# Gate-only waits, a later Silu table load and a split last tile in a fused macaron block on eight cores

## The chip, the cores and the metric

The kernel runs on 8 cores of one Trainium2 chip. Each core takes one row of the batch (512 tokens of 128 channels) and all weights; the cores do not talk to each other. The metric is device time in microseconds (us) of the slowest core.

## The reference, cut to what matters

```python
def ffn(x):                                   # applied twice, to a layer-normed x
    gate = fp4_linear(x, w_gate)              # 128 -> 352 channels
    y    = fp4_linear(x, w_up)                # 128 -> 352
    h    = silu(gate) * y
    return fp4_linear(h, w_down)              # 352 -> 128
# fp4_linear: both factors are quantized in blocks of 16 along the summed
# dimension (block maximum / 6, rounded to 0, .5, 1, 1.5, 2, 3, 4, 6), then multiplied

x = L0_attn_x                                 # (8, 512, 128)
x = x + 0.5 * ffn(layernorm(x))
x = x + attention(layernorm(x))               # 16 heads of 8, causal, latent weights
x = x + 0.5 * ffn(layernorm(x))
```

## The kernel before, in words

A core's 512 tokens are four tiles of 128. The program numbers the feed-forward tiles 0 to 7: 0 to 3 belong to the first feed-forward, 4 to 7 to the second, which takes the token tiles in the order in which attention finishes them (1, 0, 3, 2). Each engine has its own instruction list written out by hand. An engine works strictly down its list; between engines, and between dependent VectorE instructions, semaphores count finished steps.

One feed-forward tile goes like this. VectorE quantizes the normed tile (`quantize_x`, steps amax, scale, rec, norm, abs, add, take, back). TensorE transposes it (`x_transposed`, L899). ScalarE copies the transpose from PSUM (`copy_xT`, L370). TensorE multiplies with the gate weights (L905) and then with the up weights (L906), in neighbouring PSUM banks; the second of the two counts up `s_gu`. ScalarE takes Silu of the gate (`silus`, L374), or for tiles 4 and 5, which lie among the softmax exponentials, tanh (`tanhs`, L378). Both wait for `s_gu`. VectorE multiplies with up (`gate_up`, L603; for tiles 4 and 5 `gate_sigmoid` L607 and `up_gate_sigmoid` L611), then quantizes h (`quantize_h`) in the same steps; the magnitude step is ScalarE's (`magnitudes_h`, L357). TensorE transposes the three 128-column pieces of the quantized h (`h_transposed`, L915), ScalarE copies them (`copy_hT`, L382), TensorE sums three products (`downs`, L921), VectorE adds the residual (L616), and SyncE stores the tile (L289).

Tile 7 is the last. Its VectorE steps are already cut into two halves of 11 blocks (176 columns), chains 7 and 8 of `H_CHAINS`; its transposes, its copy and its products are one group each.

Attention's second half lies around tiles 4 and 5. Scores go through `exps` (L409), `values_weighted` (L1018) sums them with the values into PSUM bank 6, `copy_pv` (L415) takes the result out, `y_transposed` (L1031) transposes it, `y_normalize` (L681, L683) divides by the sums, `yn_transposed` (L1036), `copy_yT` (L419) and `project` (L1040) finish the token tile, `attn_residual` (L689) adds it, and the layer norm behind it needs GpSimd for the root (L305). ScalarE's Exp and Tanh use one table; before Silu is used again for tiles 6 and 7, another must be loaded. A one-element Silu into `spare` (L491) brings this about; it stands behind `exps(9)`, the last exponentials.

`keep_warm` (L882) issues matmuls of an identity into a bank that is free, so that TensorE stays busy; ahead of the transposes of h 7 there are 8 of them, and they wait for silu 7.

Of the kernel before, what the change touches and what calls it, by code (L numbers as in the profile page):

```python
# [11 lines left out]
P = 128  # L12
CORES = 8
T, C = 512, 128
QT = T // P
# [3 lines left out]
I = 352  # L19
BLK = 16  # L20
XB, HB = C // BLK, I // BLK
ICH = 3
IPAD = ICH * P
# [67 lines left out]
WARM_H = [16, 0, 0, 0, 0, 0, 4, 8]  # L91
# [6 lines left out]
def macaron_kernel(nc, x, wc_down, wq_up, wkv_up, wc_proj, w_gate_up, w_down, out):  # L98
    fp32, bf16 = mybir.dt.float32, mybir.dt.bfloat16
    ALU, ACT, AX = mybir.AluOpType, mybir.ActivationFunctionType, mybir.AxisListType  # L100

    with ExitStack() as ctx:
        def sb(name, shape, dt=fp32):
            return ctx.enter_context(nc.sbuf_tensor(name, shape, dt))

        def sem(name):
            return ctx.enter_context(nc.semaphore(name))


        ident = sb("ident", [P, P])  # L110
# [4 lines left out]
        wT = sb("wT", [P, 3 * IPAD])  # L115
# [14 lines left out]
        half = sb("minus_half", [P, QT])  # L130
        spare = sb("spare", [P, 1])
# [6 lines left out]
        xqT = sb("xqT", [P, 2 * QT, P])  # L138
        silu, h, hv, hm, ht = (sb(f"h_{n}", [P, 2 * QT, I]) for n in ("silu", "raw", "norm", "mag", "round"))
        h_amax, h_scale, h_rec = (sb(f"h_{n}", [P, 2 * QT * HB]) for n in ("amax", "scale", "rec"))  # L140
        hq = sb("hq", [P, 2 * QT, IPAD])
        hqT = sb("hqT", [P, 2 * QT, IPAD])
# [20 lines left out]
        PS = ctx.enter_context(nc.psum_tensor("PS", [P, 8, 512], fp32))  # L163

        def ffn_bank(n):

            return (0, 2, 4, 6, 0, 2, 6, 4)[n]


        def gate_ps(n):  # L170
            return PS[:, ffn_bank(n), 0:I]

        def hT_ps(n):
            return PS[:, ffn_bank(n), 0:IPAD]

        def up_ps(n):
            return PS[:, ffn_bank(n) + 1, 0:I]

        def xT_ps(n):
            return PS[:, ffn_bank(n) + 1, IPAD:IPAD + P]  # L180

        def down_ps(n):
            return PS[:, ffn_bank(n) + 1, IPAD:IPAD + C]
# [29 lines left out]
        def post(i):  # L213

            return PS[:, 7 if i < QT - 1 else 5, :]
# [7 lines left out]
        s_wq, s_xq, s_hq = sem("w_quantized"), sem("x_quantized"), sem("h_quantized")  # L223
# [2 lines left out]
        s_bn, s_mv, s_var, s_rstd, s_shift = sem("token_stats"), sem("mean_var"), sem("var_eps"), sem("rstd_ready"), sem("shift_ready")  # L226
        s_xn = sem("x_hat_ready")
        s_xTp, s_xT = sem("xqT_psum"), sem("xqT_ready")
        s_gs = sem("gate_times_sigmoid")
        s_gu, s_silu, s_h = sem("gate_up_ready"), sem("silu_ready"), sem("h_ready")  # L230
        s_hTp, s_hT = sem("hqT_psum"), sem("hqT_ready")
        s_down, s_res = sem("down_ready"), sem("ffn_residual")
# [24 lines left out]
        def _(sp):  # L257
# [10 lines left out]
            def load_queries(p):  # L268

                cols = slice(p * PAIR, (p + 1) * PAIR)  # L270
                for a, ready in enumerate((s_q1, s_q2, s_q3)):
                    sp.wait_ge(ready, p + 1)
                    for n, (of, _) in enumerate(TERMS):
                        if of == a:
                            row = TERM0 + n * HD
                            sp.dma_start(Q[row:row + HD, :, cols], q_part[:, a, cols]).then_inc(s_q[p], 16)
# [58 lines left out]
        def _(act):  # L335
# [18 lines left out]
            def magnitudes_h(c):  # L354
                n, a, b = H_CHAINS[c]
                act.wait_ge(s_hs["norm"], c + 1)
                nc.scalar.activation(hm[:, n, a * BLK:b * BLK], hv[:, n, a * BLK:b * BLK], ACT.Abs, scale=MAGIC).then_inc(s_hs["abs"], 1)  # L357
# [10 lines left out]
            def copy_xT(n):  # L368
                act.wait_ge(s_xTp, n + 1)
                nc.scalar.copy(xqT[:, n, :], xT_ps(n)).then_inc(s_xT, 1)  # L370

            def silus(n):
                act.wait_ge(s_gu, n + 1)
                nc.scalar.activation(silu[:, n, :], gate_ps(n), ACT.Silu).then_inc(s_silu, 1)  # L374

            def tanhs(n):
                act.wait_ge(s_gu, n + 1)
                nc.scalar.activation(silu[:, n, :], gate_ps(n), ACT.Tanh, scale=0.5).then_inc(s_silu, 1)  # L378

            def copy_hT(n):  # L380
                act.wait_ge(s_hTp, n + 1)
                nc.scalar.copy(hqT[:, n, :], hT_ps(n)).then_inc(s_hT, 1)  # L382
# [20 lines left out]
            def exps(u, some=range(HG)):  # L403
                if u >= PR_SLOTS and some[0] == 0:
                    act.wait_ge(s_pv, u - PR_SLOTS + 1)
                for hg in some:
                    at = u * HG + hg
                    act.wait_ge(s_st, at + 1)
                    nc.scalar.activation(PR[:, u % PR_SLOTS, hg, :], PS[:, st_bank(at), :], ACT.Exp, scale=SCALE).then_inc(s_exp, 1)  # L409
# [7 lines left out]
            def copy_yT(i):  # L417
                act.wait_ge(s_yTp, i + 1)
                nc.scalar.copy(ynT[:, i, :], post(i)[:, 0:P]).then_inc(s_yT, 1)  # L419
# [20 lines left out]
            copy_xT(1)  # L440
            magnitudes_w(1, slice(2 * IPAD, 3 * IPAD))
            silus(0)
            silus(1)
            copy_xT(2)
            copy_xT(3)
            copy_down()
            silus(2)
            magnitudes_h(0)
            magnitudes_h(1)
# [29 lines left out]
            copy_xT(4)  # L479
            exps(7, range(2))  # L480
            tanhs(4)
            exps(7, range(2, HG))
            copy_pv(2)
# [4 lines left out]
            copy_yT(2)  # L488
            exps(8, range(2, HG))
            exps(9)  # L490
            nc.scalar.activation(spare[:, :], half[:, 0:1], ACT.Silu)  # L491

            magnitudes_h(5)
            copy_pv(3)
            copy_hT(4)
            copy_hT(5)
            copy_yT(3)
            copy_xT(6)
            silus(6)
            copy_xT(7)  # L500
# [2 lines left out]
            copy_hT(6)  # L503
            magnitudes_h(7)
            magnitudes_h(8)
            copy_hT(7)

        @block.vector
        def _(dve):
# [89 lines left out]
            def gate_up(c):  # L599
                n, a, b = H_CHAINS[c]  # L600
                cols = slice(a * BLK, b * BLK)
                dve.wait_ge(s_silu, n + 1)
                nc.vector.tensor_tensor(h[:, n, cols], up_ps(n)[:, cols], silu[:, n, cols], ALU.mult).then_inc(s_h, 1)  # L603

# [2 lines left out]
                nc.vector.scalar_tensor_tensor(h[:, n, :], silu[:, n, :], 1.0, gate_ps(n), ALU.add, ALU.mult).then_inc(s_gs, 1)  # L607

            def up_gate_sigmoid(n):
                dve.wait_ge(s_gs, n - QT + 1)  # L610
                nc.vector.scalar_tensor_tensor(h[:, n, :], h[:, n, :], 0.5, up_ps(n), ALU.mult, ALU.mult).then_inc(s_h, 1)  # L611

# [83 lines left out]
            def side_by_side(*chains):  # L696

                for n in range(max(len(steps) for _, _, steps in chains)):
                    for of, chain, steps in chains:
                        if n < len(steps):  # L700
                            (quantize_x if of == "x" else quantize_h)(steps[n], chain)
# [161 lines left out]
        def _(pe):  # L863
# [15 lines left out]
            def keep_warm(bank, times):  # L879

                for _ in range(times):
                    nc.tensor.matmul(PS[:, bank, :].rearrange("p (n c) -> p n c", c=P), ident_bf[:, :],  # L882
                                     ident_bf[:, :].unsqueeze(1).to_broadcast([P, 4, P]), start=True, stop=True)
# [17 lines left out]
            def gates(n):  # L901
                if n == 0:
                    pe.wait_ge(s_wT, 1)
                pe.wait_ge(s_xT, n + 1)
                nc.tensor.matmul(gate_ps(n), xqT[:, n, :], wT[:, 0:I], start=True, stop=True)  # L905
                nc.tensor.matmul(up_ps(n), xqT[:, n, :], wT[:, I:2 * I], start=True, stop=True).then_inc(s_gu, 1)  # L906

            def h_transposed(n):
                pe.wait_ge(s_silu, n + 1)
                if n == 0:  # L910
                    pe.wait_ge(s_wT, 2)
                keep_warm(ffn_bank(n), WARM_H[n])
                pe.wait_ge(s_hq, 1 + max(c for c, chain in enumerate(H_CHAINS) if chain[0] == n))
                for c in range(ICH):
                    last = nc.tensor.transpose(hT_ps(n)[:, c * P:(c + 1) * P], hq[:, n, c * P:(c + 1) * P], ident[:, :])  # L915
                last.then_inc(s_hTp, 1)

            def downs(n):
                pe.wait_ge(s_hT, n + 1)
                for c in range(ICH):  # L920
                    last = nc.tensor.matmul(down_ps(n), hqT[:, n, c * P:(c + 1) * P], wT[:, 2 * IPAD + c * P:2 * IPAD + (c + 1) * P],  # L921
                                            start=(c == 0), stop=(c == ICH - 1))
                last.then_inc(s_down, 1)
# [231 lines left out]
            gates(7)  # L1155
            h_transposed(6)
            downs(6)
            h_transposed(7)
            downs(7)


def build_program():
    nc = bass.Bass("TRN2", target_bir_lowering=False)
    fp32 = mybir.dt.float32
    shapes = {"x": (T, C), "wc_down": (C, LAT), "wq_up": (LAT, HEADS * HD), "wkv_up": (LAT, 2 * HD), "wc_proj": (C, C),
              "w_gate_up": (2 * I, C), "w_down": (C, I)}
    ins = [nc.dram_tensor(name, shape, fp32, kind="ExternalInput").ap() for name, shape in shapes.items()]
    out = nc.dram_tensor("out", (T, C), fp32, kind="ExternalOutput").ap()
    macaron_kernel(nc, *ins, out)
    return nc  # L1170
# [14 lines left out]
```

## Time and profile before

| | us |
|---|---|
| median of 3 runs (lowest, highest) | 128.44 (128.03, 130.07) |
| the profiled execution, device time | 128.37 |
| its span, slowest core (core 7) | 126.8 |
| spans of the other cores | 124.2 to 125.7 |
| busy: TensorE, VectorE, ScalarE, GpSimd | 98.2, 89.7, 50.7, 13.2 |
| share of the chain that ended last: TensorE, VectorE, ScalarE, "issue" | 49%, 16%, 11%, 13% |

The span runs from the first to the last instruction that core 7 recorded. The device time of the same execution is 1.57 us longer; that part lies around the span. "Issue" is time in the chain in which an engine waited for nothing that the profile shows; small pieces of it (0.02 to 0.15 us) stand at every hand-over between engines. Times of rows below are us from the span's start on core 7. A matmul of 32-bit numbers is recorded as two instructions. The records of instructions on one engine overlap a little, since the next one starts before the last one's result is written.

### The profile page before, as it was taken

The page shows a single profiled execution, that of the slowest core. Times are in us where ns is not written, and L with a number is a line of the kernel's source. Part 1 is how long each engine was busy: PE and PEld are TensorE (multiplying, and loading weights), DVE is VectorE, ACT ScalarE, POOL GpSimd, SP SyncE. Part 2 cuts the span into 40 slices and gives each one's busy share as a digit, 9 for nine tenths or more (in the row PEclk, how much of TensorE's full clock was granted, in tenths as well). Part 3 has the DMA queues.
Part 4 walks back from the last instruction along what each step waited for, and adds up shares of the span by engine and source line. Part 5 has one row for each costly group of instructions (what it writes and reads, how often), then busy time and mean ns, then how long its engine had stood idle before and what let it go on. Part 6 is the DMA issues. An engine that isn't in the chain of part 4 may idle for free.

```text
span 126.8 us, 2147 instructions; the slowest of 8 cores (124.2 to 126.8 us)
## 1 busy us (share of the span) xinstructions
PE 98.2 (77%) x564; PEld 50.6 (40%) x564; DVE 89.7 (71%) x245; ACT 50.7 (40%) x109; POOL 13.2 (10%) x26
## 2 busy tenths in 40 slices
PE   0591798779897879877699987797898876897572
PEld 0130454444636534443254435342334223643332
DVE  5088985869984814687888756787766968686850
ACT  4006352332505313600095632656876893013320
POOL 6309800000020020000000000010100020100000
PEclk9999658999999999999999999999999999999998
DMA  0998000000000262630000000000000000000000
GB/s 20 250 193 157 7 3 0 0 0 0 3 0 5 53 53 52 60 33 6 2 2 0 0 6 1 0 0 1 4 5 0 3 0 0 21 26 0 3 20 21
DMA packets 5371, 3.20 MB, mean 25 GB/s; under 512 B 752, under 2 KB 5360, under 8 KB 5360
## 3 DMA queue, kind: packets, MB, share of 16 engines
q1 hardware_dynamic: 4832, 2.81, 12.8%
q10 hardware_dynamic: 528, 0.26, 0.7%
q8 instruction: 5, 0.08, 0.2%
q14 instruction: 6, 0.05, 0.2%
HBM read 0.94 MB, written 0.26 MB: 9 GB/s over the span
## 4 chain that ended last, share of the span: by engine, by line
PE 49%; DVE 16%; issue 13%; ACT 11%; DMA 6%; SPq 1%; POOL 1%; DVEq 1%; ACTq 0%; POOLq 0%
PE PS L882 11%; DVE nmax L669 5%; PE PS L1018 5%; PE PS L905 4%; PE PS L1002 4%; DMA w_raw<-w_gate_up 4%; PE PS L906 3%; PE PS L1006 3%; PE PS L981 3%; PE PS L921 3%; ACT PR L409 2%; DMA Q<-n_part 2%; DVE h_round L558 2%; PE PS L975 2%; ACT hqT L382 2%
## 5 line engine op out<-in xcount | busy, mean ns | idle before, releaser
L882 PE MATMUL PS<-ident_bf 128*128 128x512 bf16 x110 | 31.4, 428 | 5.4 <-POOL ident_bf L318 4.6
L409 ACT ACTIVATE PR<-PS 128x512 f32<-128x512 f32 x40 | 21.7, 597 | 18.8 <-PE PS L1002 16.0
L669 DVE TENSOR_REDUCE nmax<-PS 128x2 f32<-128x1024 f32 (+3 forms) x22 | 24.5, 1125 | 6.7 <-PE PS L981 3.6
L882 PEld LDWEIGHTS PS<-ident_bf 128*128 128x128 bf16 x110 | 11.3, 106 | 18.4 <-issue 10.4
L305 POOL TENSOR_TENSOR rstd<-var,minus_half 128x1 f32<-128x1 f32 (+2 forms) x7 | 5.0, 709 | 95.5 <-DVE var L528 95.5
L1018 PE MATMUL PS<-PR,V 128*32 128x512 f32 x80 | 10.5, 604 | 0.0
L981 PE MATMUL PS<-K,Q 112*128 112x384 bf16 (+1 forms) x32 | 8.8, 297 | 0.0
L1002 PE MATMUL PS<-Q,K 114*128 114x512 bf16 x24 | 7.6, 378 | 1.3 <-DMA Q<-n_part 0.8
L905 PE MATMUL PS<-wT,xqT 128*128 128x352 f32 x16 | 6.4, 483 | 2.1 <-ACT xqT L370 2.0
L921 PE MATMUL PS<-wT,hqT 128*128 128x128 f32 x48 | 6.5, 281 | 1.8 <-ACT hqT L382 1.8
L979 PE MATMUL PS<-later_keys,ident_bf 128*128 128x128 bf16 x32 | 7.0, 220 | 0.6 <-DVE nmax L669 0.5
L382 ACT COPY hqT<-PS 128x384 f32<-128x384 f32 x8 | 3.7, 480 | 9.1 <-PE PS L915 9.1
L980 PE MATMUL PS<-K,Q 112*128 112x128 bf16 x32 | 7.0, 220 | 0.0
L921 PEld LDWEIGHTS PS<-wT,hqT 128*128 128x128 f32 x48 | 5.7, 191 | 2.4 <-issue 2.4
L1006 PE MATMUL PS<-Q,K 114*128 114x256 bf16 x32 | 5.6, 272 | 1.3 <-ACT PR L409 0.9
L975 PE MATMUL PS<-later_keys,ident_bf 128*128 128x512 bf16 x12 | 4.5, 378 | 2.4 <-DVE nmax L669 2.1
L906 PE MATMUL PS<-wT,xqT 128*128 128x352 f32 x16 | 6.0, 459 | 0.0
L915 PE MATMUL PS<-ident,hq 128*128 128x128 f32 x24 | 3.9, 281 | 2.2 <-DVE hq L560 2.0
L558 DVE SCALAR_TENSOR_TENSOR h_round<-h_mag,h_norm 128x352 f32<-128x352 f32 (+1 forms) x9 | 4.1, 480 | 1.7 <-ACT h_mag L357 1.7
L370 ACT COPY xqT<-PS 128x128 f32<-128x128 f32 x8 | 1.9, 269 | 7.5 <-PE PS L899 7.5
L357 ACT ACTIVATE h_mag<-h_norm 128x352 f32<-128x352 f32 (+1 forms) x9 | 3.9, 461 | 1.9 <-DVE h_norm L553 1.8
L977 PE MATMUL PS<-K,Q 112*128 112x256 bf16 (+1 forms) x32 | 4.6, 245 | 0.0
(127 smaller groups left out, 154.3 us busy)
## 6 DMA issues: line engine op xcount, KB each, us to landing
Q<-mask_row SPq DMA_DIRECT2D x1, 1024.0 KB, 8.5
Q<-q_part SPq DMA_DIRECT2D x12, 64.0 KB
w_raw<-w_gate_up SPq DMA_DIRECT2D x1, 320.0 KB, 4.5
X<-x ACTq DMA_DIRECT2D x1, 256.0 KB, 5.2
out<-X SPq DMA_DIRECT2D x4, 64.0 KB, 1.6
w_raw<-w_down SPq DMA_DIRECT2D x1, 176.0 KB, 5.1
Q<-n_part SPq DMA_DIRECT2D x8, 4.0 KB, 1.9
wproj<-wc_proj SPq DMA_DIRECT2D x1, 64.0 KB, 4.1
```

The source lines that it names most:

```text
L409: nc.scalar.activation(PR[:, u % PR_SLOTS, hg, :], PS[:, st_bank(at), :], ACT.Exp, scale=SCALE).then_inc(s_exp, 1)
L669: nc.vector.tensor_reduce(to, scores, AX.X, ALU.max, negate=True).then_inc(s_smr, 1)
L882: nc.tensor.matmul(PS[:, bank, :].rearrange("p (n c) -> p n c", c=P), ident_bf[:, :], ident_bf[:, :].unsqueeze(1).to_broadcast([P, 4, P]), ...
L905: nc.tensor.matmul(gate_ps(n), xqT[:, n, :], wT[:, 0:I], start=True, stop=True)
L906: nc.tensor.matmul(up_ps(n), xqT[:, n, :], wT[:, I:2 * I], start=True, stop=True).then_inc(s_gu, 1)
L921: last = nc.tensor.matmul(down_ps(n), hqT[:, n, c * P:(c + 1) * P], wT[:, 2 * IPAD + c * P:2 * IPAD + (c + 1) * P], start=(c == 0), stop=( ...
L975: nc.tensor.matmul(PS[:, bank + n // each_bank, 0:each_bank * keys].rearrange("p (h s) -> p h s", h=each_bank), ident_bf[:, :], masks, sta ...
L979: nc.tensor.matmul(to[:, qt * P:keys], ident_bf[:, :], later[:, P:PAIR], start=True, stop=False)
L981: last = nc.tensor.matmul(to[:, 0:qt * P], queries, K[0:MAX0, 0, 0:qt * P], start=True, stop=True)
L1002: last = nc.tensor.matmul(bank, K[0:KALL, 0, keys], queries, start=True, stop=True)
L1006: last = nc.tensor.matmul(bank[:, :, half_q], K[0:KALL, 1 + upper, keys], queries[:, :, half_q], start=True, stop=True)
L1018: last = nc.tensor.matmul(PV[32 * hg:32 * hg + 32, :], V[:, kt, :], PR[:, u % PR_SLOTS, hg, :], start=(kt == 0), stop=(kt == qt))
```

## The change: what it does

Three things change.

1. The gate matmul (L905) counts up a new semaphore `s_g`, and `silus` and `tanhs` wait for it in place of `s_gu`. VectorE's `gate_up` and `up_gate_sigmoid`, which read the up product, now wait for `s_gu` themselves, ahead of their old wait.
2. The one-element Silu moves on ScalarE from behind `exps(9)` to behind `copy_yT(3)`.
3. For tile 7 the transposes of h are two groups: piece 0 (columns 0 to 127), which waits for the first half of the quantized h and goes to bank 4, and pieces 1 and 2, which wait for the second half and go to bank 3. ScalarE copies 128 and then 256 columns. The first of the three down products waits for the first copy, the second for the second.

```diff
+        last_hT_ps = PS[:, 3, P:IPAD]
...
             def silus(n):
-                act.wait_ge(s_gu, n + 1)
+                act.wait_ge(s_g, n + 1)
                 nc.scalar.activation(silu[:, n, :], gate_ps(n), ACT.Silu).then_inc(s_silu, 1)
 
             def tanhs(n):
-                act.wait_ge(s_gu, n + 1)
+                act.wait_ge(s_g, n + 1)
...
             exps(9)
-            nc.scalar.activation(spare[:, :], half[:, 0:1], ACT.Silu)
 
             magnitudes_h(5)
             copy_pv(3)
             copy_hT(4)
             copy_hT(5)
             copy_yT(3)
+            nc.scalar.activation(spare[:, :], half[:, 0:1], ACT.Silu)
             copy_xT(6)
...
             magnitudes_h(8)
-            copy_hT(7)
+            act.wait_ge(s_hTp, 2 * QT)
+            nc.scalar.copy(hqT[:, 2 * QT - 1, 0:P], hT_ps(2 * QT - 1)[:, 0:P]).then_inc(s_hT, 1)
+            act.wait_ge(s_hTp, 2 * QT + 1)
+            nc.scalar.copy(hqT[:, 2 * QT - 1, P:IPAD], last_hT_ps).then_inc(s_hT, 1)
...
             def gate_up(c):
+                dve.wait_ge(s_gu, n + 1)
                 dve.wait_ge(s_silu, n + 1)
...
             def up_gate_sigmoid(n):
+                dve.wait_ge(s_gu, n + 1)
                 dve.wait_ge(s_gs, n - QT + 1)
...
-                nc.tensor.matmul(gate_ps(n), xqT[:, n, :], wT[:, 0:I], start=True, stop=True)
+                nc.tensor.matmul(gate_ps(n), xqT[:, n, :], wT[:, 0:I], start=True, stop=True).then_inc(s_g, 1)
                 nc.tensor.matmul(up_ps(n), xqT[:, n, :], wT[:, I:2 * I], start=True, stop=True).then_inc(s_gu, 1)
...
-            h_transposed(7)
-            downs(7)
+            last = 2 * QT - 1
+            pe.wait_ge(s_silu, last + 1)
+            keep_warm(ffn_bank(last), WARM_H[last])
+            pe.wait_ge(s_hq, last + 1)
+            nc.tensor.transpose(hT_ps(last)[:, 0:P], hq[:, last, 0:P], ident[:, :]).then_inc(s_hTp, 1)
+            pe.wait_ge(s_hq, last + 2)
+            for c in range(1, ICH):
+                part = nc.tensor.transpose(last_hT_ps[:, (c - 1) * P:c * P], hq[:, last, c * P:(c + 1) * P], ident[:, :])
+            part.then_inc(s_hTp, 1)
+            for c in range(ICH):
+                if c < 2:
+                    pe.wait_ge(s_hT, last + 1 + c)
+                part = nc.tensor.matmul(down_ps(last), hqT[:, last, c * P:(c + 1) * P], wT[:, 2 * IPAD + c * P:2 * IPAD + (c + 1) * P],
+                                        start=(c == 0), stop=(c == ICH - 1))
+            part.then_inc(s_down, 1)
```

ScalarE's list from the last exponentials to the Silu of tile 6, before (L409 exps, L491 the one-element Silu, L357 magnitudes of h 5, L415 the values' sum of the last attention tile, L382 the transposed h of tiles 4 and 5, L419 the transposed y, L370 the transposed x of tile 6, L374 Silu):

```order
L409 ACTIVATE PR<-PS 128x512 [waits scores_ready] x3
L491 ACTIVATE spare<-minus_half 128x1
L357 ACTIVATE h_mag<-h_norm 128x352 [waits h_norm_done]
L415 COPY pvS<-PS 128x512 [waits pv_group_done,y_psum]
L382 COPY hqT<-PS 128x384 [waits hqT_psum] x2
L419 COPY ynT<-PS 128x128 [waits yT_psum]
L370 COPY xqT<-PS 128x128 [waits xqT_psum]
L374 ACTIVATE h_silu<-PS 128x352 [waits gate_up_ready]
```

The same stretch with the change:

```order
L411 ACTIVATE PR<-PS 128x512 [waits scores_ready] x3
L359 ACTIVATE h_mag<-h_norm 128x352 [waits h_norm_done]
L417 COPY pvS<-PS 128x512 [waits pv_group_done,y_psum]
L384 COPY hqT<-PS 128x384 [waits hqT_psum] x2
L421 COPY ynT<-PS 128x128 [waits yT_psum]
L499 ACTIVATE spare<-minus_half 128x1
L372 COPY xqT<-PS 128x128 [waits xqT_psum]
L376 ACTIVATE h_silu<-PS 128x352 [waits gate_ready]
```

The one-element Silu, and the table load that goes with it, moved past five instructions, and the Silu of tile 6 waits for the gate alone. TensorE's list at the end, before (L906 the up product of tile 7, L882 keep_warm, L915 transposes, L921 down products of tiles 6 and 7):

```order
L882 MATMUL PS<-ident_bf 128x512 [waits silu_ready]
L882 MATMUL PS<-ident_bf 128x512 x7
L915 MATMUL PS<-ident,hq 128x128 [waits h_quantized]
L915 MATMUL PS<-ident,hq 128x128 x2
L921 MATMUL PS<-wT,hqT 128x128 [waits hqT_ready]
L921 MATMUL PS<-wT,hqT 128x128 x2
L102 UNCONDITIONAL_BRANCH
```

and with the change:

```order
L889 MATMUL PS<-ident_bf 128x512 [waits silu_ready]
L889 MATMUL PS<-ident_bf 128x512 x7
L1169 MATMUL PS<-ident,hq 128x128 [waits h_quantized]
L1172 MATMUL PS<-ident,hq 128x128 [waits h_quantized]
L1172 MATMUL PS<-ident,hq 128x128
L1177 MATMUL PS<-wT,hqT 128x128 [waits hqT_ready] x2
L1177 MATMUL PS<-wT,hqT 128x128
L102 UNCONDITIONAL_BRANCH
```

The count of instructions is the same; one of three transposes and one of three products have a wait of their own, and the 8 keep_warm matmuls still stand ahead of all of them.

## Rows read from the trace of the kernel before

**Rows 1.** The page, TensorE's granted clock in 40 slices, in tenths.
```profile
PEclk9999658999999999999999999999999999999998
```

**Rows 2.** The timeline of ScalarE, table load and after: start, duration, then [idle before <-releaser].
```profile
102.31 1.28 ACT L491 ACT_TABLE_LOAD   x1
103.71 0.48 ACT L357 ACTIVATE h_mag<-h_norm 128x352 f32<-128x352 f32 x1
104.10 0.57 ACT L415 COPY pvS<-PS 128x512 f32<-128x512 f32 x1
107.25 0.27 ACT L419 COPY ynT<-PS 128x128 f32<-128x128 f32 x1
110.31 0.27 ACT L370 COPY xqT<-PS 128x128 f32<-128x128 f32 x1 [2.79 <-PE PS L899]
```

**Rows 3.** The timeline of TensorE and VectorE in the same stretch.
```profile
101.52 1.98 PE L1018 MATMUL PS<-PR,V 128*32 128x512 f32 x16
104.91 0.63 PE L1031 MATMUL PS<-ident,pvS 128*128 128x128 f32 x4 [0.94 <-ACT pvS L415]
...
103.25 0.34 DVE L589 TENSOR_SCALAR x_hat<-X,mv,rstd 128x128 f32<-128x128 f32 x1 [0.50 <-POOL rstd L305]
104.29 0.53 DVE L558 SCALAR_TENSOR_TENSOR h_round<-h_mag,h_norm 128x352 f32<-128x352 f32 x1 [0.70 <-ACT h_mag L357]
106.11 0.21 DVE L681 RECIPROCAL den<-PS 128x16 f32<-128x16 f32 x1
```

**Rows 4.** The timeline around tile 5's gate, up and tanh.
```profile
96.30 0.76 PE L905 MATMUL PS<-wT,xqT 128*128 128x352 f32 x2
97.74 0.46 ACT L378 ACTIVATE h_silu<-PS 128x352 f32<-128x352 f32 x1 [1.11 <-PE PS L906]
98.31 0.52 DVE L607 SCALAR_TENSOR_TENSOR h_raw<-h_silu,PS 128x352 f32<-128x352 f32 x1 [0.72 <-ACT h_silu L378]
```

**Rows 5.** The timeline behind tile 4's tanh.
```profile
93.65 1.06 PE L1018 MATMUL PS<-PR,V 128*32 128x512 f32 x8
94.89 0.59 ACT L415 COPY pvS<-PS 128x512 f32<-128x512 f32 x1
```

**Rows 6.** The chain of waits at tile 2's transpose: start, duration, what held it.
```profile
23.90 0.19 issue
```

**Rows 7.** The timeline of tile 6, from its gate product to gate times up.
```profile
110.72 0.83 PE L905 MATMUL PS<-wT,xqT 128*128 128x352 f32 x2 [0.50 <-ACT xqT L370]
111.38 0.76 PE L906 MATMUL PS<-wT,xqT 128*128 128x352 f32 x2
112.23 0.46 ACT L374 ACTIVATE h_silu<-PS 128x352 f32<-128x352 f32 x1 [1.66 <-PE PS L906]
112.30 0.28 DVE L555 SCALAR_TENSOR_TENSOR x_mag<-x_mag,x_norm 128x128 f32<-128x128 f32 x1
112.80 0.52 DVE L603 TENSOR_TENSOR h_raw<-PS,h_silu 128x352 f32<-128x352 f32 x1 [0.22 <-ACT h_silu L374]
```

**Rows 8.** The timeline where tile 7's Silu and VectorE's tile 6 meet.
```profile
117.02 0.47 ACT L374 ACTIVATE h_silu<-PS 128x352 f32<-128x352 f32 x1 [1.04 <-PE PS L906]
117.69 0.52 DVE L560 TENSOR_TENSOR hq<-h_round,h_scale 128x352 f32<-128x352 f32 x1 [0.46 <-DVE h_round L558]
```

**Rows 9.** The timeline of the last tile, from VectorE's last quantizing step.
```profile
121.64 0.58 DVE L560 TENSOR_TENSOR hq<-h_round,h_scale 128x176 f32<-128x176 f32 x2
122.37 0.52 PE L915 MATMUL PS<-ident,hq 128*128 128x128 f32 x3
122.98 0.48 ACT L382 COPY hqT<-PS 128x384 f32<-128x384 f32 x1 [2.21 <-PE PS L915]
123.60 0.91 PE L921 MATMUL PS<-wT,hqT 128*128 128x128 f32 x6 [0.71 <-ACT hqT L382]
```

**Rows 10.** The timeline: 8 keep_warm matmuls near the end, and 4 early ones.
```profile
120.33 1.89 PE L882 MATMUL PS<-ident_bf 128*128 128x512 bf16 x8
...
18.57 1.85 PE L882 MATMUL PS<-ident_bf 128*128 128x512 bf16 x4
```

More of the change, by code:

```diff
@@ L228, in macaron_kernel @@
         s_xTp, s_xT = sem("xqT_psum"), sem("xqT_ready")
-        s_gs = sem("gate_times_sigmoid")
+        s_g, s_gs = sem("gate_ready"), sem("gate_times_sigmoid")
         s_gu, s_silu, s_h = sem("gate_up_ready"), sem("silu_ready"), sem("h_ready")
```

## The prediction, made before the changed kernel ran

> **What bounds the kernel now.** I read the chain of waits first. It takes 49% of its length on TensorE, 16% on VectorE and 11% on ScalarE, and hands over every few tenths of a microsecond. No engine is the bound; a step that is late on any of them is. So each edit is priced where it stands, from the timelines around it, and a gain at one place is carried on only if what comes next was waiting for it. TensorE's clock is at the upper level everywhere but in two slices early on [rows 1].
>
> Then four places. (a) At 102.31 ScalarE loads Silu's table for 1.28 us and comes to its next real work, the magnitudes of h 5, only at 103.71, 1.40 later [rows 2]. VectorE stood idle for 0.70 for those magnitudes, and TensorE 0.94 for the copy of the values' sum behind them [rows 3]. (b) Later ScalarE is idle 2.79 us ahead of the transpose of tile 6 [rows 2]. (c) Each Silu or tanh starts about 0.09 behind the end of the *up* product; for tile 6 that end is 111.38 + 0.76 = 112.14, the gate product having ended at 110.72 + 0.83 = 111.55 [rows 7]. (d) In the last tile transposes, copy, products and residual come one after the other with nothing beside them [rows 9].
>
> **The change part by part, in the order of time.** All times are those of the profiled execution, whose own device time is 128.37 us, 1.57 more than its span; the median of the runs is 128.44.
>
> *Tiles 0 to 3.* The two Silus of tiles 0 and 1 can start 0.6 sooner. TensorE does not wait for them, but ScalarE's copy of tile 2's transpose stands behind Silu 1 in its list: the chain shows 0.19 of hand-over there [rows 6] where the last step of such a hand-over usually takes 0.04. I take the difference, 0.15. Bounds: 0 (TensorE had other work) and 0.6, the whole of the up product. 0.15 is what the row itself shows. What follows on TensorE and VectorE waited for this copy in turn, so it stays.
>
> *Tanh 4.* The sum of the third attention tile ends at 93.65 + 1.06 = 94.71 and its copy starts at 94.89, 0.18 later [rows 5], 0.09 more than a Silu takes behind its product; ScalarE came from exponentials that had run late behind tanh 4. I take 0.10. Bounds 0 and 0.18. TensorE runs without a gap behind this, up to the last exponentials, so 0.10 passes on and no more.
>
> *Tanh 5.* The gate product ends at 96.30 + 0.76 = 97.06, tanh started at 97.74 and VectorE sat idle 0.72 for it [rows 4]. Tanh can start at 97.15 and VectorE's next step at 97.72 in place of 98.31: 0.59 sooner. VectorE has no other wait from there to the root at GpSimd, whose result it used at 103.25 [rows 3]; x_hat then ends near 103.25 + 0.34 - 0.59 = 103.00.
>
> *The table load away from (a).* Magnitudes of h 5 start at 102.35 and end at 102.83 in place of 104.19. VectorE's next step starts at about 103.0, where x_hat ends, in place of 104.29 [rows 3]: 1.3 sooner. The copy of the values' sum cannot follow so far. The sum ends at 101.52 + 1.98 = 103.50 [rows 3], so the copy starts at 103.58 in place of 104.10: 0.52 sooner. It ends at 104.15, TensorE's transposes of y start 0.24 later as before, at 104.39, and end at 105.02. VectorE can divide at 105.11 in place of 106.11 [rows 3], and was ready at 106.11 - 1.3 = 104.8. The later of the two decides: **1.00**. Before, it was VectorE's own row of work that held the division; now it is the sum, its copy and the transposes. I carry 1.00 on: normalized y, its transpose and copy (107.25 becomes 106.25), the projection, the down products and tile 6's transpose hang on it in a row. Bounds: 0.52 (the shift of the copy alone) and 1.40 (all that ScalarE loses).
>
> *The table load in its new place.* It starts when the copy of y ends, 107.25 + 0.27 - 1.00 = 106.52, and with 1.40 is over at 107.92. The copy of tile 6's transpose is wanted at 110.31 - 1.00 = 109.31 [rows 2]. The cover is the 2.79 of idle time; 1.39 of it is left, so the price is 0. If it weren't there, the load would cost its 1.40 on the way to tile 6. The Trainium skill ("ScalarE: Activation LUTs", What ACT_TABLE_LOAD costs) gives 1283 ns for the load and 1380 ns of drain, 2.66 us per switch. Here the trace agrees with the first, and the second is not in it: 0.02 separates the exponentials from the load, and 0.11 of 1.40 is all that follows it besides. By the page's figure the load would end near 109.2, at the very edge of the cover, and the sum would lose at most 0.1.
>
> *Silu 6.* It can start at 111.63 and end at 112.09. But VectorE comes to gate times up only after its step of 112.30, and independent VectorE steps follow each other at 0.2, so 112.50 in place of 112.80 [rows 7]: **0.30**. The up product is there at 112.14 + 0.09 = 112.23, so the wait that was added costs nothing. Everything VectorE does up to its last step follows in a row. Bounds 0.20 (it starts only at the end of the step before, 112.58) and 0.59.
>
> *Silu 7.* It ended at 117.02 + 0.47 = 117.49, but VectorE turned to tile 7 only behind its step of 117.69 [rows 8]. Starting it sooner is worth 0; the work that hides it is tile 6's quantizing.
>
> *The last tile.* The second half of h is quantized at 121.64 + 0.58 = 122.22, the three transposes go from 122.37 to 122.89, the copy from 122.98 to 123.46, six product records from 123.60 to 124.51 [rows 9]. The 8 keep_warm matmuls end at 120.33 + 1.89 = 122.22 [rows 10], so piece 0, though its half was ready some 0.25 before that, starts no sooner than 122.22. One transpose and one copy of 128 columns take about 0.28 and 0.27 (the latter from the copies of one tile [rows 2]), so that copy is over at about 122.85. Pieces 1 and 2 end near 122.80; a copy of 256 columns lies between 0.27 and 0.48, 0.38. It runs from 122.87 to 123.25, the products of pieces 1 and 2 start at 123.38, and four records in place of six take about 0.72. The end is 124.10 in place of 124.51: **0.42**. Bounds: 0.1 (piece 0's transpose and copy push the second copy back) and 0.75 (nothing but the second half's work counts, with both groups perfectly overlapped).
>
> *The added waits.* VectorE gets one more instruction ahead of nine steps. The old wait comes last and the added one is met earlier or in VectorE's busy time, so 0. Bounds 0 and 9 x 0.04 = 0.36.
>
> Sum: 0.15 + 0.10 + 1.00 + 0.30 + 0.42 = 1.97. 128.37 - 1.97 = 126.40, on the scale of the median 126.47. I say **126.5 us**, 1.5% less.
>
> **The rivals.**
>
> *Part of it does not pass on.* If VectorE does not get its 0.59 from tanh 5 (its list has a residual that waits for a projection between), x_hat ends at 103.59, the table gives 0.70 and not 1.00, and with 0.15 for the last tile the gain is 1.4: 127.0. For it: every term above assumes that nothing new comes last. Against: TensorE's side is worked out with each hand-over as it stands.
>
> *The gains are hidden nearly everywhere*: only the copy's 0.52 and 0.2 besides, 127.7. For it: keep_warm matmuls stand in TensorE's list at four places after 104 and may take up what comes sooner. Against: only those of the last tile end where their successor starts.
>
> *More than forecast.* Just before tile 6's last quantizing step VectorE is idle for 0.46 with no other engine named [rows 8]; it stands at this step on the other cores too. If it belongs to a place in the instruction list, nine waits move it, perhaps under the wait for the magnitudes of h. With it and the upper bound of the last tile: 1.97 + 0.46 + 0.33 = 2.8, 125.7. It may as well land where it costs the same.
>
> *Slower: TensorE's clock falls behind tile 6's gate product.* Four keep_warm matmuls took 1.85 at 18.57, eight took 1.89 at 120.33 [rows 10]; the early slices show the granted clock between its levels, 1.2 of 2.4 GHz being the lower [rows 1]. From 110.72 to 124.51 TensorE's work comes to some 8 us, which would take 6.3 more: 128.4 - 2.0 + 6.3 = 132.8. It decides for slower by 2% once about 5.7 us of that work, most of the stretch, are at the lower level. Against: no slice of the second half shows it, and the change adds no gap in which TensorE is idle.
>
> **How the numbers follow.** The forecast, a gain of 1.6 to 2.4: 0.53. Part not passed on, 1.0 to 1.6: 0.23. Hidden nearly everywhere, under 1.0: 0.10. More than forecast: 0.10, of which 0.07 beyond 2%. Slower by the clock: 0.04. What a measurement of this kernel can tell from no change is about 2%, 2.57 us, that is 125.87 and 131.01. So faster 0.07, within 0.90, slower 0.03. The range must leave out at most 0.2: from 125.9 to 127.6 it holds the forecast, the case under it, and parts of the next two.
>
> **What would show it.** Right: no table load between the exponentials and the magnitudes of h 5; one load of 1.28 inside ScalarE's idle time ahead of tile 6's copy, of which over 1 us is left; the copy of the last values' sum 0.08 behind that sum; VectorE's wait ahead of the division owed to TensorE's transposes; tile 6's Silu starting 0.09 behind the end of its gate product, before the up product ends; about 1.7 us in place of 2.1 from the last tile's transposes to the end of its products. Wrong: VectorE starting tanh 5's product no sooner relative to TensorE; the copy of tile 6's transpose right behind the table load; a wait for `s_gu` that ends last; a lower granted clock after 105.

## The result, and the profile after

The changed kernel takes 126.85 us (median of 20 runs, 125.87 to 128.30), the kernel before 128.56 us (median of its now 20 runs, 127.75 to 135.45). The ratio is 0.9852, 95% interval 0.9824 to 0.9880: 1.9 us, 1.5% faster. The ratio leaves out executions in a slower state, in which some cores show a lower granted clock and the time is longer (five of the changed kernel's 20, its profiled one among them), while the medians hold all of them. In the execution that was profiled core 5 was late (span 126.3 us at a mean granted clock of 0.959; the other cores have 122.1 to 125.2 us and 0.971 to 0.986). The rows below are of core 0 (124.6 us), and are compared by distances between steps, which agree on all eight cores to 0.02 us but for the stretches named below.

The page of the changed kernel (core 5), busy time by engine, TensorE's granted clock in 40 slices, and the engines' shares of the chain that ended last:

```profile
PE 97.1 (77%) x564; PEld 50.5 (40%) x564; DVE 89.7 (71%) x245; ACT 51.4 (41%) x110; POOL 13.2 (10%) x26
...
PEclk9997555999999999999999999999999999999999
...
PE 49%; DVE 18%; issue 12%; ACT 8%; DMA 7%; POOL 1%; SPq 1%; DVEq 1%; POOLq 1%; ACTq 0%
```

No engine has fewer instructions than before. ScalarE's share of the chain fell from 11% to 8%, and the clock is at its upper level throughout the second half, as in [rows 1] up to its last slice. The low slices lie early, ahead of every place that the change touches but the first tiles.

ScalarE's timeline of core 0 around the two places of the table load (start, duration, instruction, then idle time before it and who ended it):

```profile
96.94 0.47 ACT L380 ACTIVATE h_silu<-PS 128x352 f32<-128x352 f32 x1 [0.52 <-PE PS L912]
...
101.91 0.49 ACT L359 ACTIVATE h_mag<-h_norm 128x352 f32<-128x352 f32 x1
103.39 0.59 ACT L417 COPY pvS<-PS 128x512 f32<-128x512 f32 x1 [0.99 <-PE PS L1025]
...
106.15 0.27 ACT L421 COPY ynT<-PS 128x128 f32<-128x128 f32 x1 [0.40 <-PE PS L1043]
106.44 1.28 ACT L499 ACT_TABLE_LOAD   x1
107.73 0.20 ACT L499 ACTIVATE spare<-minus_half 128x1 f32<-128x1 f32 x1
109.21 0.27 ACT L372 COPY xqT<-PS 128x128 f32<-128x128 f32 x1 [1.27 <-PE PS L906]
110.55 0.47 ACT L376 ACTIVATE h_silu<-PS 128x352 f32<-128x352 f32 x1 [1.07 <-PE PS L912]
```

The magnitudes of h 5 follow the exponentials at once, where [rows 2] have 1.40 us between. The load lies in the idle time ahead of tile 6's copy, and 1.27 us of that is still left. Tanh 5 and Silu 6 are now released by L912, the gate product, where [rows 4, 7] name L906, the up product.

VectorE's timeline of core 0, the same stretch:

```profile
102.44 0.35 DVE L594 TENSOR_SCALAR x_hat<-X,mv,rstd 128x128 f32<-128x128 f32 x1 [0.51 <-POOL rstd L307]
102.70 0.52 DVE L563 SCALAR_TENSOR_TENSOR h_round<-h_mag,h_norm 128x352 f32<-128x352 f32 x1
...
104.96 0.26 DVE L688 RECIPROCAL den<-PS 128x16 f32<-128x16 f32 x1 [0.36 <-PE PS L1038]
```

In [rows 3] VectorE waited 0.70 for ScalarE at the second of these and came to the third without a wait. Now it waits 0.36 at the third, for TensorE's transposes of y. The bound has changed hands there.

To see where the time came from, I cut the program at steps that every kernel has, and took the distance from start to start on each core. The table has the medians over eight cores for the kernel before, the changed one and six of the experiments below. Stretches in which no kernel differs from the one before by over 0.1 us are left out, and so are two that vary from core to core. The one from the second to the third values' copy took 19.13 to 19.61 on the cores of the kernel before and 19.13 to 19.57 on those of the changed one. The one from the start to tile 0's copy took 18.4 to 20.6 and 18.2 to 22.1, so a whole span says little about a change of 2 us.

| from start of ... to start of ... | before | changed | e1 | e2 | e3 | e4 | e5 | e6 |
|---|---|---|---|---|---|---|---|---|
| copy of x's transpose, tile 0 to tile 2 | 3.47 | 3.22 | 3.22 | 3.47 | 3.47 | 3.47 | 3.21 | 3.21 |
| attention's transpose copy, first to second | 8.19 | 8.55 | 8.56 | 8.19 | 8.18 | 8.55 | 8.55 | 8.18 |
| values' copy, third to fourth | 9.21 | 8.71 | 9.14 | 8.78 | 9.21 | 9.21 | 9.14 | 8.71 |
| fourth values' copy to division of y | 2.01 | 1.57 | 2.01 | 1.65 | 2.01 | 2.01 | 2.01 | 1.57 |
| division to copy of x's transpose, tile 6 | 4.20 | 4.25 | 4.20 | 4.20 | 4.20 | 4.20 | 4.20 | 4.25 |
| that copy to gate times up, tile 6 | 2.49 | 2.20 | 2.21 | 2.50 | 2.50 | 2.50 | 2.20 | 2.20 |
| gate times up, tile 6 to tile 7 | 5.33 | 4.97 | 4.97 | 5.35 | 5.33 | 5.33 | 4.96 | 4.96 |
| last tile's first quantized half to last residual | 2.98 | 2.54 | 2.99 | 2.98 | 2.54 | 2.98 | 2.54 | 2.54 |

Changed against before: 0.25 - 0.36 + 0.50 + 0.44 - 0.05 + 0.29 + 0.36 + 0.44 = 1.87 us, which is 1.5% of 128.56, as measured. As a check, from tile 0's copy to the last instruction the medians are 105.84 before and 104.18 after, 1.66 less, and the uneven stretch from the second to the third values' copy happens to be 0.21 longer in the changed kernel's profile. Two entries were in no step of the prediction: 0.36 lost between the attention's copies, and 0.36 gained between tiles 6 and 7.

### The profile page after: what moved, and what is told of

The parts are those of the page before. It is cut to its first block, busy times and chain, and to the rows that moved or that the text cites. A ratio compares the mean times of both kernels' runs of the same rounds, so it can differ in the third digit from the quotient of the medians.

```text
span 126.3 us, 2160 instructions; the slowest of 8 cores (122.1 to 126.3 us)
## 1 busy us (share of the span) xinstructions
PE 97.1 (77%) x564; PEld 50.5 (40%) x564; DVE 89.7 (71%) x245; ACT 51.4 (41%) x110; POOL 13.2 (10%) x26
## 4 chain that ended last, share of the span: by engine, by line
PE 49%; DVE 18%; issue 12%; ACT 8%; DMA 7%; POOL 1%; SPq 1%; DVEq 1%; POOLq 1%; ACTq 0%
PE PS L889 9%; PE PS L1025 7%; DVE nmax L676 5%; DMA w_raw<-w_gate_up 5%; PE PS L1009 4%; PE PS L912 3%; PE PS L1013 3%; PE PS L913 3%; PE PS L988 3%; DMA Q<-n_part 2%; PE PS L982 2%; DVE stats L518 2%; PE PS L986 2%; PE PS L984 1%; PE PS L928 1%
## 5 line engine op out<-in xcount | busy, mean ns | idle before, releaser
L889 PE MATMUL PS<-ident_bf 128*128 128x512 bf16 x110 | 30.3, 416 | 5.4 <-POOL ident_bf L320 4.6
L912 PE MATMUL PS<-wT,xqT 128*128 128x352 f32 x16 | 6.4, 483 | 1.9 <-ACT xqT L372 1.8
L928 PE MATMUL PS<-wT,hqT 128*128 128x128 f32 x42 | 5.6, 280 | 1.1 <-ACT hqT L384 1.1
L384 ACT COPY hqT<-PS 128x384 f32<-128x384 f32 x7 | 3.2, 481 | 6.3 <-PE PS L922 6.3
L928 PEld LDWEIGHTS PS<-wT,hqT 128*128 128x128 f32 x42 | 5.0, 192 | 1.5 <-issue 1.5
L550 DVE TENSOR_REDUCE w_amax<-w_raw 128x48 f32<-128x768 f32 (+1 forms) x2 | 1.5, 748 | 5.2 <-DMA w_raw<-w_gate_up 5.2
L349 ACT ACTIVATE w_mag<-w_norm 128x768 f32<-128x768 f32 (+1 forms) x2 | 1.4, 689 | 9.0 <-DVE w_norm L558 9.0
```

## The experiments

**What they had to decide.** Theory A: each edit gains what its place shows, and a gain passes on only where something waited. Theory S, formed on the two surprises: VectorE's instruction supply stalls for about 0.4 us at fixed numbers of its list, and the added waits moved work across them. The stall of 0.46 ahead of hq [rows 8] stands at number 438 if the branch at the head of the list is 0 and every instruction and every wait counts one. The new gap of the changed kernel, in VectorE's timeline of core 0, is this:

```profile
42.93 0.49 DVE L518 BATCH_NORM_STATS2 stats<-X 128x6 f32<-128x128 f32 x2
43.88 0.25 DVE L526 BATCH_NORM_AGGREGATE mv<-stats 128x2 f32<-128x6 f32 x2 [0.47 <-DVE stats L518]
```

Counted in the same way it is number 182, and 438 - 182 = 256. Before the change, number 182 was the wait for GpSimd's root, where VectorE waits for GpSimd and a stall is covered; the four added waits of tiles 0 to 3 moved the moments there. With seven added waits, number 438 is now the wait between h_rec and h_norm, and h_norm followed h_rec in 0.39, as it did in the kernel before. So the gap ahead of hq is gone.

**e1: only the gate-only waits.** The diff is the part of the change on `s_g`, `silus`, `tanhs`, `gate_up` and `up_gate_sigmoid`.

```diff
-                act.wait_ge(s_gu, n + 1)
+                act.wait_ge(s_g, n + 1)
...
+                dve.wait_ge(s_gu, n + 1)
                 dve.wait_ge(s_silu, n + 1)
```

> Only the gate-only waits, on the kernel before. Theory A (gains pass on only where something waited): tile 0's to tile 2's transpose copy 3.22 us in place of 3.47, tile 6's copy to gate times up 2.20 in place of 2.49, and nothing at the division of the last y, because the table load still holds the magnitudes of h 5 (copy of the values' sum to division stays 2.01). Theory A with theory S (VectorE loses 0.4 us at a fixed number of its instruction list, 182 and 438 counted from its branch with every wait as one instruction): first to second attention transpose copy 8.55 in place of 8.19, and tile 6's to tile 7's gate times up 4.97 in place of 5.33. In all 0.5 to 0.6 us faster than before, ratio 0.995. Rival (the stall belongs to the data or to the step, not to the number): 8.19 and 5.33 stay. Rival (the added waits cost 0.04 each on VectorE): every stretch with one is longer by 0.04.

Ratio 0.9947 (0.9917 to 0.9976); the stretches came out at 3.22, 2.21, 8.56 and 4.97. Both shifts of 0.36 come with the waits alone, as theory S has it; that they come from the numbers and not from Silu's earlier start is for e4 to show. One figure was not expected: third to fourth values' copy is 9.14 and not 9.21, so tanh 5's early start helps a little on ScalarE even with the table load in place.

**e2: only the table load moved.**

```diff
             exps(9)
-            nc.scalar.activation(spare[:, :], half[:, 0:1], ACT.Silu)
...
             copy_yT(3)
+            nc.scalar.activation(spare[:, :], half[:, 0:1], ACT.Silu)
```

> Only the Silu table load moved, on the kernel before. Theory A: the copy of the last values' sum comes 0.50 sooner after the third (8.71 us in place of 9.21); VectorE reaches the division only 0.70 sooner, since tanh 5 still waits for the up product, so copy of the sum to division is 1.81 in place of 2.01 (1.57 with the whole change). The rest unchanged; 0.65 to 0.70 us faster, ratio 0.995. Rival B (the table load is worth its whole 1.40): division 1.4 sooner, ratio 0.989. Rival C (the load is in the way in its new place too): division to tile 6's copy longer than 4.25, no gain.

Ratio 0.9958 (0.9923 to 0.9992). The copy gained 0.43 and the division 0.36 more, 0.79 in all where 0.70 was expected; VectorE's next step starts 0.27 behind the start of x_hat here and does not wait for the end of its record, 0.35. Rivals B and C fall: the whole 1.40 would have shown as 1.4 less up to the division, and the way to tile 6's copy did not grow.

**e3: only the split last tile.**

```diff
-            h_transposed(7)
-            downs(7)
+            nc.tensor.transpose(hT_ps(last)[:, 0:P], hq[:, last, 0:P], ident[:, :]).then_inc(s_hTp, 1)
+            pe.wait_ge(s_hq, last + 2)
...
-            copy_hT(7)
+            nc.scalar.copy(hqT[:, 2 * QT - 1, 0:P], hT_ps(2 * QT - 1)[:, 0:P]).then_inc(s_hT, 1)
+            act.wait_ge(s_hTp, 2 * QT + 1)
+            nc.scalar.copy(hqT[:, 2 * QT - 1, P:IPAD], last_hT_ps).then_inc(s_hT, 1)
```

> Only the last tile in two parts, on the kernel before. Theory A: last quantizing step to the last residual 2.54 us in place of 2.98, all else unchanged, 0.43 us faster, ratio 0.9965. Rival: the part is worth more when TensorE reaches it sooner, so less than 0.3 here.

Ratio 0.9950 (0.9922 to 0.9978); the last stretch is 2.54. The part is worth 0.44 by itself, and the same inside the whole change.

**e4: four waits that wait for nothing, on the kernel before.**

```diff
             dve.wait_ge(s_wgu, 32)
+            for _ in range(4):
+                dve.wait_ge(s_pads, 1)
```

> The kernel before with four more waits on VectorE near the start of its list, each long satisfied, at a place where it waits for its first data anyway; nothing else differs. Theory S (a stall of 0.4 us at numbers 182 and 438 of VectorE's list): number 182 becomes the moments of the second half's layer norm, right behind a wait, so 0.36 to 0.41 us appear there (first to second attention transpose copy 8.55 in place of 8.19); number 438 becomes the add step of h 6, again right behind a wait, so the 0.46 us idle moves from the last quantizing step of tile 6 to that add step, and tile 6's to tile 7's gate times up stays 5.33. 0.36 us slower than before in all. Rival (the stall belongs to the step or the data): both stretches stay as before, no change, and the idle 0.46 stays ahead of hq.

Ratio 1.0085 (1.0048 to 1.0121): slower. VectorE's timeline of core 0, three places:

```profile
16.40 0.43 DVE L553 SCALAR_TENSOR_TENSOR x_norm<-x_hat,x_rec 128x256 f32<-128x256 f32 x1 [0.34 <-issue]
...
43.12 0.25 DVE L521 BATCH_NORM_AGGREGATE mv<-stats 128x2 f32<-128x6 f32 x2 [0.47 <-DVE stats L513]
...
115.35 0.52 DVE L558 SCALAR_TENSOR_TENSOR h_round<-h_mag,h_norm 128x352 f32<-128x352 f32 x1 [1.04 <-ACT h_mag L357]
116.61 0.52 DVE L560 TENSOR_TENSOR hq<-h_round,h_scale 128x352 f32<-128x352 f32 x1
```

The same gap of 0.47 now stands at the same BATCH_NORM_AGGREGATE as in the changed kernel. The idle time ahead of hq is gone, and the one ahead of the add step is 1.04 in place of 0.69. Same work, same data, only numbers shifted: theory S holds and its rival falls. The first line is a third place that I had not expected, 0.34 near number 54, which is 128 below 182. It puts 0.35 into VectorE's steps there on all eight cores, but that it reaches the end is not shown: from VectorE's first amax of x to the copy of tile 0 both kernels have a median of 5.65, and their cores spread over more than 1 us. The 0.36 at number 182 alone is 0.28%, below the interval; with 0.34 more it is 0.55%, inside. The rest of the 0.85% has no place of its own.

**e5: the changed kernel with the table load in its old place.** The diff is that of e2 the other way round.

> The changed kernel with the table load back behind the last exponentials; the gate-only waits and the split last tile stay. Theory A (table and tanh 5 need each other): the division of the last y comes no sooner than before, so the third values' copy to the fourth is 9.21 us and from there to the division 2.01; against the changed kernel 0.93 us slower, that is more than the 0.65 to 0.70 that the table load alone gives on the kernel before. Rival (the parts simply add): 0.65 to 0.70 slower than the changed kernel. Against the kernel before: 0.95 us faster, ratio 0.9925.

Ratio 0.9911 (0.9885 to 0.9937). Third to fourth copy 9.14, from there to the division 2.01: the load is worth 0.43 + 0.44 - 0.05 = 0.82 in the changed kernel and 0.79 alone (e2). The size lies between theory A's 0.93 and the rival's 0.65 to 0.70, so neither forecast it. But the parts nearly add, as the rival has it: the two values of the load differ by 0.03 where theory A had over 0.2, and tanh 5's 0.6 is worth 0.07 with the load in its old place and 0.10 with it moved.

**e6: stalls put under other waits.**

```diff
+GATE_ONLY = (1, 4, 5, 6)
...
             def silus(n):
-                act.wait_ge(s_g, n + 1)
+                act.wait_ge(s_g if n in GATE_ONLY else s_gu, n + 1)
...
-                dve.wait_ge(s_gu, n + 1)
+                if n in GATE_ONLY:
+                    dve.wait_ge(s_gu, n + 1)
                 dve.wait_ge(s_silu, n + 1)
...
             def values(p):
-                dve.wait_ge(s_kvp, p + 1)
+                if p:
+                    dve.wait_ge(s_kvp, p + 1)
```

> The changed kernel with gate-only waits for tiles 1, 4, 5 and 6 alone (the others wait for the up product as before) and without one wait of VectorE that an earlier one makes needless, so that number 182 of VectorE's list is the wait for GpSimd's root again and number 438 the wait ahead of tile 6's take step. Theory S: both stalls are hidden, first to second attention transpose copy 8.19 us and tile 6's to tile 7's gate times up 4.97; tile 0's to tile 2's copy stays 3.22, so 0.36 us less than the changed kernel, ratio to the kernel before 0.9825. Rival (stall tied to the step): 8.55 stays, ratio 0.985. Rival (tile 0's early Silu matters too): tile 0's to tile 2's copy over 3.22.

125.84 us, ratio 0.9794 (0.9768 to 0.9819): faster than both kernels. All three stretches are as expected (3.21, 8.18, 4.96). Against the changed kernel the stretches give 0.36 us; the ratios give 0.6%, 0.7 us, and their intervals just miss each other. From tile 0's copy to the end the profile has 103.53 against 104.18, and 0.25 of these 0.65 lie in the uneven stretch from the second to the third values' copy (19.05 to 19.69 on the cores of e6). So the part beyond 0.36 is not shown to be the edit's. The early Silu of tile 0 was worth nothing.

**e7: five keep_warm matmuls in place of eight** ahead of the last transposes (`WARM_H` ends in 5).

> The changed kernel with 5 keep_warm matmuls ahead of the last transposes in place of 8. Theory W (they hold back the transpose of piece 0, which then holds the second copy): the transpose of piece 0 starts 0.15 to 0.2 us sooner, the second copy follows the second group of transposes by 0.09 and no longer the first copy, and last quantizing step to last residual is 2.45 us in place of 2.54. Rival (the second half of h decides alone): 2.54 stays. Rival (fewer of them let TensorE's clock fall before the products): granted clock under 1.0 at the end and products longer than 0.7.

One run, 126.32 us, so there is no ratio. 2.54 stayed: theory W falls. The granted clock is 1.00 from 116 us to the end of the products, and the product records take 1.15 as with eight, so the rival of the clock falls too. The timelines of core 0, e7 first and then the changed kernel:

```profile
118.97 0.58 DVE L565 TENSOR_TENSOR hq<-h_round,h_scale 128x176 f32<-128x176 f32 x2
119.45 0.30 PE L1169 MATMUL PS<-ident,hq 128*128 128x128 f32 x1 [0.54 <-DVE hq L565]
```

```profile
119.90 0.59 DVE L565 TENSOR_TENSOR hq<-h_round,h_scale 128x176 f32<-128x176 f32 x2
...
120.38 0.30 PE L1169 MATMUL PS<-ident,hq 128*128 128x128 f32 x1
120.64 0.41 PE L1172 MATMUL PS<-ident,hq 128*128 128x128 f32 x2
...
120.78 0.27 ACT L509 COPY hqT<-PS 128x128 f32<-128x128 f32 x1 [1.74 <-PE PS L1169]
121.14 0.37 ACT L511 COPY hqT<-PS 128x256 f32<-128x256 f32 x1
```

Piece 0's transpose starts 0.48 behind the start of the quantized halves in both. With five warm matmuls TensorE stands idle for 0.54 and waits for the first half; with eight they end near that moment. The first half is ready later than I had put it, and two limits coincide.

**e8: e6 with one more wait that waits for nothing.**

```diff
             dve.wait_ge(s_pads, 1)
             dve.wait_ge(s_wgu, 32)
+            dve.wait_ge(s_pads, 1)
```

> The kernel of e6 with one more wait, long satisfied, near the start of VectorE's list, where VectorE waits for its first data. Theory S: number 182 becomes the variance step behind a wait, so first to second attention transpose copy grows from 8.19 us to about 8.55; number 438 becomes the add step of h 6 right behind the wait for ScalarE's magnitudes, so tile 6's to tile 7's gate times up grows from 4.97 to about 5.33. One wait costs about 0.7 us, ratio to the kernel before 0.985 to 0.99. Rival (a wait costs its own 0.04): no stretch grows, ratio as in e6, 0.979. Rival (the number matters only roughly): one of the two grows, or neither.

Ratio 0.9890 (0.9835 to 0.9944), where e6 had 0.9794, 1.2 us slower. On core 0 the two stretches grew to 8.54 and 5.31. VectorE's timeline there:

```profile
43.30 0.17 DVE L534 TENSOR_SCALAR var<-mv 128x2 f32<-128x2 f32 x1 [0.46 <-DVE mv L527]
...
90.00 0.20 DVE L555 RECIPROCAL x_rec<-x_scale 128x8 f32<-128x8 f32 x1 [0.45 <-DVE x_scale L553]
...
114.06 0.53 DVE L564 SCALAR_TENSOR_TENSOR h_round<-h_mag,h_norm 128x352 f32<-128x352 f32 x1 [1.04 <-ACT h_mag L360]
```

The stall sits one step later than in e1, e4 and the changed kernel, at the variance, since only one number was added and not four. One wait of no content costs 0.36 + 0.35 us in these two stretches; the rest of the 1.2 us has no place of its own. The numbers decide, to within one instruction. The middle line is at number 310, 128 above 182; it is on a stretch where VectorE isn't the bound. Near number 54, too, VectorE's steps take 0.18 more than in e6. So this kernel shows a delay at 54, 182, 310 and 438, which are 128 apart.

The traces hold one more sign. The pages list a DMA queue of the kind "instruction" like this (packets, MB, share):

```profile
q14 instruction: 6, 0.05, 0.2%
```

Each of the six packets has 8192 bytes. In all ten traces, on all eight cores, one of them starts 0.4 to 2.1 us behind each of VectorE's numbers 54, 182, 310 and 438; the other two lie elsewhere. So a piece of some engine's list is fetched each time that VectorE passes one of these numbers, whether the stall shows or is covered.

## Why the prediction was right or wrong, point by point

- **Tiles 0 to 3, 0.15.** Mechanism right, term too small: 0.25 (e1). The chain's row [rows 6] is measured from the end of *both* transposes of tiles 2 and 3, which are recorded together, while the first copy needs only the first: it starts 0.62 behind the start of tile 2's transpose before and 0.36 after.
- **Tanh 4, 0.10.** Not seen. From the copy of tile 4's transpose to the third values' copy it is 91.45 to 94.89, 3.44, before, and 91.24 to 94.68, 3.44, on core 0 after. The 0.18 between the sum and its copy [rows 5] was not lateness of ScalarE: that copy has two waits ahead of it in the list, and in the changed kernel the fourth, which nothing holds on ScalarE (idle 0.99), also starts 0.17 behind its sum.
- **Tanh 5, 0.59 on VectorE.** Right: x_hat stands 8.36 behind the third values' copy before and 7.76 after. But of the 0.30 that it was to add to the table load, it adds 0.15 up to the division (0.94 against e2's 0.79), since TensorE's transposes of y decide the division.
- **The table load away, 1.00.** Measured 0.50 + 0.44 = 0.94 up to the division, with tanh 5; the mechanism (copy by the sum, division by the transposes) is as stated and shows as VectorE's wait of 0.36. The missing 0.06 is made of two parts. From the sum's end to the division it is 1.74 where 1.61 was put, 0.09 of it because the copy starts 0.17 behind the sum and not 0.08; and the sum itself came 0.07 sooner, which was not put. A further 0.05 is lost at the division: normalized y starts 0.36 behind it, where it was 0.31 (e2 has 0.31 too). So 0.89 of the 1.00 was carried on. The split between the load and tanh 5 was off: alone the load gives 0.79, where 0.70 was worked out.
- **The load in its new place, 0.** Right: 1.27 of cover left. The Trainium skill ("ScalarE: Activation LUTs", What ACT_TABLE_LOAD costs) has 1.38 us of drain per switch besides the load; from the load's start to the end of the one-element Silu is 1.49 here, so nothing like it is exposed.
- **Silu 6, 0.30.** Right: 0.29 from tile 6's copy to gate times up, in e1 as in the changed kernel. From the division on the gain is 6.69 - 6.45 = 0.24, but the 0.05 is that of the division and not of this step; from normalized y to tile 6's copy both kernels take 3.89.
- **Silu 7, 0.** Right: in e6 it waits for the up product again, and tile 6 to tile 7 stays at 4.96.
- **The last tile, 0.42.** Measured 0.44 (e3), the two copies at 0.27 and 0.37 where 0.27 and 0.38 were put. The times in the prediction themselves give 124.51 - 124.10 = 0.41. Its sign of 1.7 us from the first transpose to the end of the products was too short: it is 1.96, as piece 0 now starts 0.48 behind the start of the quantized halves where the group of three started 0.73 behind. That keep_warm holds back piece 0 is not shown: it coincides with the first half's arrival (e7).
- **The added waits, 0.** This step failed in its reason, and its sum held by luck. Four of them cost 0.36 at number 182, and seven of them take the 0.46 away at number 438, of which 0.36 is gained. Had only the loss come, the whole gain would have been 1.5. The prediction had seen the second of these as a rival and missed the first.

The forecast of 126.5 stands against 126.85, and its sum of 1.97 against 1.87 from the stretches. That closeness is in part luck: besides the two stalls, tiles 0 to 3 brought 0.10 more than was put, and tanh 4 0.10 less. The table load, Silu 6 and the last tile, 1.72 of the sum, came to 1.62 with what was lost at the division, and by the mechanisms stated.

Of the rivals, none came in full; "more than forecast" named the right stall but not its twin. The clock stayed at its upper level after 105, so "slower" did not come; its 6.3 us do not follow from its rows, as 8 us of work in which four matmuls take the time of eight would take about 7.7 more.

## What to carry to other kernels

Cut two traces at steps that both have and compare the distances core by core: here they agree to 0.02 us, two uneven stretches aside, while whole runs spread over 2 us, and two errors of 0.36 that cancel become visible. Before moving work off an engine, find what ends last once it is gone: 1.40 us taken off ScalarE were worth 0.8, because the copy waits for a product and the division for a transpose. In a list where an engine steps from wait to wait, an idle time that names no other engine and stands at the same step on all cores is worth counting to its instruction number: one harmless wait more or less can move it.

## What the runs showed of the hardware that was not expected

VectorE's list has a place every 128 numbers, at 54, 182, 310 and 438, at which its next instruction can come 0.35 us late or a little more, whatever stands there. It is exposed where an instruction behind a late wait has the number (0.36 at the moments in the changed kernel, e1 and e4; at the variance in e8; 0.35 at number 310 in e8). It is hidden where VectorE has something else to wait for at that moment: GpSimd's root at 182 (before, e6), or its own running instruction at 438, which there is a wait for VectorE's last step (the changed kernel, e1, e6). Near 54, 0.35 shows in e4, 0.18 in e8 and nothing in the kernel before.

The Trainium skill ("Runtime: NRT & Kernel Launch", Instruction fetch mechanics) describes instruction memory filled in blocks of 256 instructions (16 KiB), with the crossing "mostly hidden". Here the distance is 128, and the packets of queue q14 that follow each of the four numbers have 8 KB: half of the page's block in both, and by either pair an estimate of 64 bytes for each number. That the crossing is hidden does not hold for a list that waits at nearly every step, where 0.36 us come through. No edit tried the fetch itself; what the runs show is that the stall goes by the number and that a fetch follows each such number.

A second fact bears on the 0.08 that the prediction put behind the sum. On core 0 of the changed kernel ScalarE's instructions with one wait ahead of them start 0.09 to 0.12 us behind the end of what they waited for, and the last values' copy, with two waits, 0.17. TensorE's gate products, with one wait, start 0.14 behind the copy that they need, and its transposes of y 0.25 with two waits and 0.35 with three.
